# Output projection of an attention layer: each 512-column product issued as two of 256 columns

**Profiler page.** The page is one execution under the profiler, slowest core; times in us unless marked ns, Lnnn a source line. Parts: engine busy times, 40 slices in busy tenths (PEclk is TensorE's granted clock), DMA queues, the critical chain, the costliest instruction groups (busy, mean ns, idle before and its releaser), DMA issues. The chain is left out here.

```text
span 3095.4 us, 60250 instructions
## 1 busy us (share of the span) xinstructions
PE 2869.6 (93%) x16652; PEld 2328.8 (75%) x16652; DVE 1786.9 (58%) x4737; ACT 1411.7 (46%) x3919; POOL 811.7 (26%) x1072
## 2 busy tenths in 40 slices
PE   5858488999999969999999999999999999879999
PEld 4334326888888858888888888888888888768887
DVE  3642376878777126666666666666666666532222
ACT  2720395666566324555455555545554455321111
POOL 0100014666666112322232223222322232000000
PEclk8879798999999979999999999999999999989999
DMA  6322332323333254434444434443444344343332
GB/s 218 128 55 92 134 105 80 107 94 105 94 101 99 106 182 140 158 140 141 135 155 142 141 134 156 142 141 134 153 145 141 134 152 147 113 149 121 117 131 79
DMA packets 229582, 397.65 MB, mean 128 GB/s; under 512 B 23661, under 2 KB 114029, under 8 KB 229494
## 3 DMA queue, kind: packets, MB, share of 16 engines
q1 hardware_dynamic: 192630, 262.39, 25.1%
q0 software_dynamic: 36864, 134.23, 13.1%
HBM read 295.90 MB, written 100.66 MB: 128 GB/s over the span
## 5 line engine op out<-in xcount | busy, mean ns | idle before, releaser
L1283 ACT ACTIVATE at_probs<-at_scores,at_least 128x544 f32<-128x544 f32 x512 | 382.8, 748 | 761.5 <-DVE at_least L1224 666.3
L1149 PE MATMUL at_psS<-at_K,at_Q 128*128 128x256 f32 (+1 forms) x2048 | 608.8, 420 | 15.5 <-POOL at_K L1055 15.5
L1224 DVE CUSTOM_DVE_ANT_0 at_scores<-at_psS,at_mask 128x544 f32<-128x544 f32 x512 | 370.6, 724 | 187.5 <-PE at_psS L1149 183.4
L1149 PEld LDWEIGHTS at_psS<-at_K,at_Q 128*128 128x128 f32 x2048 | 348.5, 190 | 104.6 <-issue 15.7
L960 POOL TENSOR_TENSOR pr_m<-pr_u,crossed 128x256 f32<-128x256 f32 x320 | 356.1, 1133 | 211.6 <-DVE pr_u L913 211.6
L1173 PEld LDWEIGHTS at_psO<-at_PT,at_V 128*128 128x128 f32 x2048 | 308.8, 191 | 57.3 <-DMA at_V<-in_L_cond_v_cache,at_rows_slot 3.1
L812 PE MATMUL pr_ps<-pr_WH,XH 128*128 128x512 f32 x768 | 316.3, 412 | 0.0
L1173 PE MATMUL at_psO<-at_PT,at_V 128*128 128x128 f32 x2048 | 311.4, 275 | 2.7 <-DMA at_V<-in_L_cond_v_cache,at_rows_slot 2.2
L1179 PE MATMUL at_psO<-at_PT,at_V 128*128 128x128 f32 x2048 | 312.3, 275 | 0.0
L1160 PE MATMUL at_psP<-ident,at_probs 128*128 128x128 f32 x2048 | 309.4, 274 | 2.0 <-DVE at_probs L1248 1.5
L812 PE MATMUL pr_ps<-pr_WH,XL 128*128 128x512 f32 x768 | 303.3, 395 | 0.0
(11 more groups left out here) (155 smaller groups left out, 4648.2 us busy)
## 6 DMA issues: line engine op xcount, KB each, us to landing
qT<-pr_turned_out SPq DMA_DIRECT2D x128, 256.0 KB, 2.3
at_Q<-qT SPq DMA_DIRECT2D x64, 512.0 KB, 3.3
oT<-at_out SPq DMA_DIRECT2D x64, 512.0 KB, 5.4
ol_o<-oT SPq DMA_DIRECT2D x32, 1024.0 KB, 6.8
l0w_nat<-in_L_cond_weight SPq DMA_DIRECT2D x16, 1024.0 KB, 5.4
x<-l_y_row SPq DMA_DIRECT2D x48, 256.0 KB, 2.0
l_x_row<-x SPq DMA_DIRECT2D x32, 256.0 KB, 2.7
l2w_nat<-in_L_cond_weight SPq DMA_DIRECT2D x8, 1024.0 KB, 6.6
```

Source lines behind the costliest of these rows:

```text
L1149: last = nc.tensor.matmul(part.rearrange("p (n k) -> p n k", k=PSIZE), Q[:, s, h, :], K[:, s, pages, h, :], start=True, stop=True)
L1224: nc.vector.tensor_tensor_reduce(out=scores[:, h % 2, :], in0=psS[:, h % 2, FROM:FROM + KEYS], in1=mask[:, s, :], scale=-SCALE, scalar=-MA ...
L1283: nc.scalar.activation(probs[:, h % 2, :], scores[:, h % 2, :], ACT.Exp, bias=least[:, h % 2:h % 2 + 1], scale=-1.0, accum_out=total[:, h ...
```

**Starting point.**

| | us |
|---|---|
| measured time, median of 3 (lowest, highest) | 3102.7 (3102.53, 3103.99) |
| span of the profiled execution | 3095.4 |
| TensorE matmuls (PE) busy | 2869.6 (93%) |
| TensorE weight loads (PEld) busy | 2328.8 (75%) |
| VectorE (DVE) / ScalarE (ACT) / GpSimd (POOL) busy | 1786.9 / 1411.7 / 811.7 |
| output projection's 1536 products, first to last start | 2741.0 to 3091.7 |
| share of line 1459 in the chain that ended last | 11% |

**Reference program.**

```python
def _L3_cond_ref(x, Wq, Wk, Wv, Wo, ...):      # HQ, D, HID = 32, 128, 512
    ...
    probs = jax.nn.softmax(scores, axis=-1)
    o = jnp.einsum('bhqk,bkhd->bqhd', probs, v_all)
    o = o.reshape(bsz, seqlen, HQ * D)          # [64, 32, 4096]
    return jnp.einsum('bse,de->bsd', o, Wo)     # Wo [512, 4096]

x = x + _L3_cond_ref(...)
```

**Patch.** Each product over 512 streamed columns becomes two over 256, one after the other, with the same stationary operand; they write the two halves of the same bank. The start flag stands at the first of all products of a tile, the stop flag at the last.

```diff
                         for h in range(HALF):
                             for n, (x, wt) in enumerate(((OH, WH), (OH, WL), (OL, WH))):
-                                last = nc.tensor.matmul(ps[:, r, :], x[:, half, h, :], wt[:, half * HALF + h, :],
-                                                        start=half == 0 and h == 0 and n == 0,
-                                                        stop=half == 1 and h == HALF - 1 and n == 2)
+                                for m in range(2):
+                                    last = nc.tensor.matmul(ps[:, r, m * D // 2:(m + 1) * D // 2], x[:, half, h, :],
+                                                            wt[:, half * HALF + h, m * D // 2:(m + 1) * D // 2],
+                                                            start=half == 0 and h == 0 and n == 0 and m == 0,
+                                                            stop=half == 1 and h == HALF - 1 and n == 2 and m == 1,
+                                                            skip_group_check=True)
                         last.then_inc(done, 1)
```

**After the run.** The kernel now needs 0.54% more time.

| | before | after |
|---|---|---|
| measured time, median of 3, us | 3102.7 | 3119.29 |
| lowest, highest, us | 3102.53, 3103.99 | 3116.26, 3119.78 |
| span of the profiled execution, us | 3095.4 | 3114.5 |

The kernel became slower: ratio 1.0054, 95% interval 1.0039 to 1.0069, 16.6 us between the medians. (The two profiled executions are 19.1 us apart. Before the last stage the length of a run varies by several microseconds: over all runs of this document the stage began between 2739.8 and 2752.2 us.)

What follows compares the result with a forecast made beforehand. TensorE was taken to bound the last stage: 3072 x 0.1145 = 352 us, 3 us over 349, with nothing else on the path changed. The forecast was 3106 us, range 3095 to 3135.

Steps and rivals of the forecast that it cites:

- its likeliest case: Whole kernel: measured time within 0.2% of before, chance 0.46.
- a rival that the prediction had named and priced, a cost for each instruction: Last stage: 14 ns beyond streaming are paid per instruction, 21 us more, 3124 us; slower in general had chance 0.42.
- another mechanism: Last stage: a 256-column product costs half of a 512-column one or a nanosecond more, 352 us against 349.
- That TensorE bounds the last stage: Last stage, from 2741 to 3091.7 us: TensorE is busy throughout, VectorE and ScalarE only follow.
- That the load is repeated for the second half: Last stage: each of the 1536 added matmul instructions brings a weight load, though the second half uses the same weights.
- That loads of 188 ns don't set the pace: Last stage: loads overlap one another; a pace of 188 ns would give 578 us, 228 us more.
- That a product of 256 columns costs half of one of 512, 113.5 to 114.5 ns,: Last stage: 3072 products at 0.1145 us make 352 us, 3 us over 349.
- the 112 ns between attention's weighting products: Attention: four products, a load before each, start 0.112 us apart; at that pace the last stage would win 5 us.

**Why the prediction was right on the range and wrong on its likeliest case.**

The prediction was 3106 us with a range of 3095 to 3135, likeliest within 0.2% of before, and 42% for slower by more. The measured 3119.3 us lies inside the range, 0.54% over before, so its likeliest case didn't come about. The range holds the measured time because it reached over a rival that the prediction had named and priced, a cost for each instruction; the sum that gave 3106 us came from another mechanism, which failed.

**Main cause.** Each float32r product instruction of the output projection costs 13.3 ns beside the streaming of its columns, whether these are 256 or 512: starts lie 226.6 ns apart at 512 columns (213.3 of streaming) and 120.0 ns at 256 (106.7). The change doubled the instructions from 1536 to 3072. The stage that ends the kernel grew from 351.12 to 371.46 us, 20.3 us, or 13.2 ns for each instruction added. The 13.3 ns go with the width of the stationary operand that each instruction loads anew: with 64 of 128 stationary columns 6.8 ns were left, with 96 columns 9.5 ns, about 0.1 ns for each column. With 64 the stage was back at 351.6 us although it had as many instructions as the change. And they go with the operand type: with bf16 operands in the same 3072 instructions 2.4 ns were left and the stage lasted 337.2 us.

**That TensorE bounds the last stage** was right: it is one unbroken chain of products in both traces, and the waits of ScalarE, which grew from 129 to 163 us, cost nothing.

**That the load is repeated for the second half** was right: 3072 loads for 3072 products, although the two of a pair have the same stationary operand.

**That loads of 188 ns don't set the pace** was right at 256 columns: products came every 120.0 ns with loads of 192 ns, and every 112.0 ns with loads of 188 ns when only 240 columns streamed. The floor that there is showed up at the half clock: there products of 240 columns and products of 128 columns both came every 213 ns, 256 cycles. That this is the length of a load of 128 columns is argued from the loads' records, which grow by 2 cycles for each column, and not shown by a run of its own. If it is, load and stream are of one length at 256 columns.

**That a product of 256 columns costs half of one of 512, 113.5 to 114.5 ns,** was the step that failed. It took the 14 ns that aren't streaming as going with the columns, and they go with the instruction: 120.0 ns measured, 5.5 ns over the term, and 3072 x 0.0055 = 17 us of the stage's 20.3; the other 3 us the prediction had allowed for. The prediction had named this as the strongest way to end slower, with 1536 x 0.014 = 21 us, and that sum was right within 1 us.

**The evidence for the failed step was taken from another kind of product.** The prediction took over the 112 ns between attention's weighting products of 128 columns. They are plain f32, where one instruction takes two cycles for each column that streams, so 107 of the 112 ns are streaming. Such products pay little per instruction: in the expert layer of the kernel before four of them with 512 columns stand in one line of the timeline (start, length in us),

```profile
302.33 1.88 PE L527 MATMUL l_ps<-l_WT,XT 128*128 128x512 f32 x4
```

and with 0.592 us for one record they start (1.88 - 0.592) / 3 = 0.429 us apart, against 1024 cycles = 426.7 ns. The line of the timeline names f32 for both kinds, so a pace must be taken over from a product with the same operand type and the same cycles for each column. That the extra time is 0 at the half clock did not help to choose: it is so for one product of 512 columns and for two of 256 alike.

The Trainium skill ("TensorE: Matmul & The Clock Gate", section "Back-to-back issue gap") gives N / 2.4 + 2.5 ns as the isolated gap between matmuls of N columns at the full clock, with a constant that doesn't grow with N. The same kernel with bf16 operands (2.4 ns over its columns) and the f32 line above (2.6 ns) agree with it; the float32r products measured 13.3 ns. By that rule the change would have cost about 1536 x 0.0025 = 4 us, an estimate from that page, and the trace shows five times as much. The same page (section "Step-by-step: what each phase is for") says that stationary and streamed operands have read ports of their own, so that a load takes no reading bandwidth from a running matmul. With float32r a load isn't free for all that: with 128, 96 and 64 stationary columns the products, whose stream was the same, came every 120.0, 116.2 and 113.4 ns. Whether the loss lies in reading or elsewhere in TensorE these runs don't tell.

**What stays open** is by what means the wider stationary operand holds up the products. The runs with 64 and 96 stationary columns narrowed the output along with the load; that the output alone costs nothing like it is shown by bf16, with a full output and 2.4 ns, but no run changes the load alone. A load that takes reading slots from a full-rate 4-byte stream would fit all of it: the cost in proportion to the stationary columns, its absence with bf16, its near absence with f32 at two cycles a column, and its absence at the half clock. No run here measures such a contention by itself, and an exchange step inside the array that only shows at the full clock isn't ruled out. That the two halves share a PSUM bank is ruled out: with the halves in two banks the pace stayed at 120.0 ns.

**What to carry to other kernels.**

Splitting a product of 512 columns in two adds a weight load and, with float32r operands and 128 stationary columns at the full clock, 13 ns of TensorE time for each added instruction, even if the stationary operand is the same as in the instruction before; on a TensorE-bound stage multiply that by the added instructions. Before dividing a measured pace in two, split it into streaming (columns / clock) and the rest, and find out from two column counts of the same operand type whether the rest goes with the columns or with the instruction; here the two clock levels couldn't tell. Keep a float32r product at 256 streamed columns or more for a 128-column stationary operand: at the half clock products of 240 and of 128 columns took 256 cycles all the same.

**What the runs showed of the hardware that was not expected.**

- The extra time of a float32r product goes with the stationary columns and not with the streamed ones: 13.3 ns at 128 (with 512 or 256 streamed), 9.5 at 96, 6.8 at 64, 2.4 for bf16 at 128. At the 1.2 GHz level it is gone (0.427 us for one product of 512 columns or two of 256).
- A float32r product with 128 stationary columns took at least 256 cycles: 213 ns at the half clock with 256, 240 or 128 streamed columns, though the record of its load lasts 333 ns there. The length of a load's record is not its price.
- With four products of 128 columns the granted clock stayed at 0.50 for the whole stage, 1311 us, whereas in all other runs it rose to 1.00 a few microseconds after the stage began. TensorE's row was busy without a gap in it (1000.00 of 1000 us); why the clock stayed is open. The kernel took 957 us more than before. By the estimate of 107 ns, 6144 instructions at the full clock instead of 351 us of stage would be some 306 us more; the half clock doubled that stage.
